# Graph network kernel: in three convolutions, the first tile of a pair is turned between the edges of the next two tiles

## What was changed

TensorE turns the first tile of the pair before right after the edges of the current first tile, ahead of the mix. The second tile is turned where both were, behind the edges of the current second tile. A new semaphore, `even_turned`, counts the first tile's turns. VectorE's sum of a first tile waits for it in place of `pair_turned`, and ScalarE's copy waits for both. For the last, single tile the new place raises both semaphores.

```diff
@@ in conv_sum (VectorE)
-                wait_pair(vec, pair_turned, pair_at(p, turned))
+                wait_pair(vec, pair_turned if i else even_turned, pair_at(p, turned))
@@ in conv_step (ScalarE)
                 if n(1):
                     c = s - 1
+                    act.wait_ge(even_turned, pair_at(p, c))
                     act.wait_ge(pair_turned, pair_at(p, c))
@@ in conv_step (TensorE)
+                def turn_tile(i):
+
+                    for k in range(K):
+                        f = i * F + k * P
+                        ins = turn(pair_turn_ps[:, f:f + P], pair_rows[:, i, k * P:(k + 1) * P])
+                    return ins
+
                 if n(0):
                     at = pair_range(TENSOR, s)
                     pe.wait_ge(sums_read, sums_at(p, s * 2 - 2))
                     conv_edges(p, s * 2, at[0], acc(s * 2, 0, F))
+                if n(1):
+                    c = s - 1
+                    pe.wait_ge(sums_read, sums_at(p, c * 2))
+
+                    wait_pair(pe, pair_cols, pair_at(p, c - 1))
+                    ins = turn_tile(0).then_inc(even_turned, 1)
+                    if n(1) == 1:
+                        pe.sem_inc(pair_turned, 1)
                 if n(2):
                     c = s - 2
                     pe.wait_ge(pair_cols, pair_at(p, c))
...
                 if n(0) > 1:
                     pe.wait_ge(sums_read, sums_at(p, s * 2 - 1))
                     conv_edges(p, s * 2 + 1, at[1], acc(s * 2 + 1, 0, F))
-                if n(1):
-                    c = s - 1
-                    pe.wait_ge(sums_read, sums_at(p, c * 2 + n(1) - 1))
-
-                    wait_pair(pe, pair_cols, pair_at(p, c - 1))
-                    for i in range(n(1)):
-                        for k in range(K):
-                            f = i * F + k * P
-                            ins = turn(pair_turn_ps[:, f:f + P], pair_rows[:, i, k * P:(k + 1) * P])
-                    ins.then_inc(pair_turned, 1)
+                if n(1) == 2:
+                    pe.wait_ge(sums_read, sums_at(p, s * 2 - 1))
+                    turn_tile(1).then_inc(pair_turned, 1)
```

More of the change, by code:

```diff
@@ L339, in build_gnn @@
         pair_turned, pair_cols, pair_mixed = (sem(f"pair_{k}") for k in ("turned", "cols", "mixed"))
+        even_turned = sem("even_turned")
         pair_normed, pair_neg, pair_elu, pair_done = (sem(f"pair_{k}") for k in ("normed", "neg", "elu", "done"))
```

## What the kernel has to compute

```python
def _gcn_conv(x, W, b, src, dst, norm, n_nodes):
    h = x @ W
    msg = h[src] * norm[:, None]
    out = jax.ops.segment_sum(msg, dst, num_segments=n_nodes)
    return out + b
...
for W, b, a, g, beta in layers:
    c = _gcn_conv(h, W, b, src, dst, norm, n_nodes)
    c = c * jax.nn.sigmoid(a)
    c = _layernorm(c, g, beta)
    h = jax.nn.elu(c)
return _gcn_conv(h, W3, b3, src, dst, norm, n_nodes)
```

## Baseline

| what | value |
|---|---|
| median of the runs | 6978.09 us |
| the profiled execution's own time | 6977.4 us |
| its span | 6975.5 us |
| TensorE matmuls busy | 4458.0 us (64%) |
| VectorE busy | 3753.2 us (54%) |
| ScalarE busy | 605.1 us (9%) |
| GpSimd busy | 4686.0 us (67%) |
| one gather (line 1201), 4704 in all | 986 ns mean, 4637.1 us |
| idle of GpSimd ahead of gathers | 2065.4 us |
| chain that ended last: GpSimd, TensorE, issue, VectorE | 33%, 21%, 19%, 16% |

### Profiler output for the unedited kernel

The page is one execution under the profiler, slowest core; times in us unless marked ns, Lnnn a source line. Parts: engine busy times, 40 slices in busy tenths (PEclk is TensorE's granted clock), DMA queues, the critical chain, the costliest instruction groups (busy, mean ns, idle before and its releaser), DMA issues.

```text
span 6975.5 us, 113242 instructions
## 1 busy us (share of the span) xinstructions
PE 4458.0 (64%) x22557; PEld 3667.0 (53%) x22656; DVE 3753.2 (54%) x10472; ACT 605.1 (9%) x1438; POOL 4686.0 (67%) x4897
## 2 busy tenths in 40 slices
PE   6455665566676566777445566667777766766666
PEld 4345554444554445555334444456666655565665
DVE  7234566224455123455223445678777767777776
ACT  0000000000000000000000001001122220111111
POOL 2777775777774777775577777677655537776552
PEclk9555666788888778888555677898888888888887
DMA  3111221333332333332111222455443325444332
GB/s 79 52 53 56 60 59 52 104 104 109 109 112 76 104 104 104 106 107 80 43 52 54 59 62 60 137 150 152 133 121 116 110 78 148 148 141 125 113 106 60
DMA packets 312599, 662.85 MB, mean 95 GB/s; under 512 B 85145, under 2 KB 134312, under 8 KB 312482
## 3 DMA queue, kind: packets, MB, share of 16 engines
q0 software_dynamic: 200704, 514.10, 25.4%
q1 hardware_dynamic: 64590, 111.62, 5.4%
q10 hardware_dynamic: 47188, 35.73, 1.6%
HBM read 625.40 MB, written 35.72 MB: 95 GB/s over the span
## 4 chain that ended last, share of the span: by engine, by line
POOL 33%; PE 21%; issue 19%; DVE 16%; DVEq 8%; DMA 2%; POOLq 1%; ACT 0%; SPq 0%; ACTq 0%
POOL ring L1201 33%; PE acc_ps L1561 8%; DVEq L366 4%; PE q_ps L1495 3%; PE acc_ps L1505 2%; DMA ring<-rows,idx_stage 2%; PE mix_pair_ps L1704 2%; DVE wide L795 2%; DVE dots L798 2%; PE bank L1455 1%; PE mix_pair_ps L1590 1%; DVE masks L607 1%; DVE msg L816 1%; DVE rows L763 1%; PE mix_pair_ps L1480 1%
## 5 line engine op out<-in xcount | busy, mean ns | idle before, releaser
L1201 POOL DMA_INDIRECT ring<-rows,idx_stage x4704 | 4637.1, 986 | 2065.4 <-issue 1675.9
L1561 PE MATMUL acc_ps<-ring,masks 128*128 x7808 | 2011.3, 422 | 1560.2 <-SPq L1117 1027.7
L1561 PEld LDWEIGHTS acc_ps<-ring,masks 128*128 128x128 f32 x7808 | 1596.1, 256 | 1943.0 <-issue 1796.8
L607 DVE SCALAR_TENSOR_TENSOR masks<-dst_f,neg_first,lane 128x256 f32<-128x256 f32 x1952 | 904.7, 484 | 2274.7 <-PE acc_ps L1561 1899.5
L1495 PE MATMUL q_ps<-own,conv_only 128*128 (+1 forms) x3904 | 635.9, 321 | 383.0 <-DVE conv_only L615 381.1
L1505 PE MATMUL acc_ps<-msg,masks 128*128 x3904 | 618.4, 306 | 374.1 <-DVE msg L816 372.4
L1495 PEld LDWEIGHTS q_ps<-own,conv_only 128*128 128x128 f32 x3904 | 579.5, 230 | 420.5 <-issue 414.1
L1505 PEld LDWEIGHTS acc_ps<-msg,masks 128*128 128x128 f32 x3904 | 546.2, 209 | 457.2 <-issue 454.6
L615 DVE TENSOR_SCALAR conv_only<-conv_only,node_id 128x512 f32 x488 | 244.5, 501 | 478.2 <-PE q_ps L1495 175.6
L629 DVE SCALAR_TENSOR_TENSOR masks<-dst_f,neg_first,lane 128x512 f32<-128x512 f32 x488 | 365.5, 749 | 23.0 <-issue 15.2
L798 DVE TENSOR_REDUCE dots<-wide 128x32 f32<-128x512 f32 x392 | 269.0, 686 | 13.4
(11 more groups left out here) (201 smaller groups left out, 3732.6 us busy)
## 6 DMA issues: line engine op xcount, KB each, us to landing
conv_only<-dst_rows SPq DMA_DIRECT2D x394, 256.0 KB, 3.4
ring<-rows,idx_stage POOLq DMA_INDIRECT x4704
rows<-own ACTq DMA_DIRECT2D x48, 256.0 KB
rows<-wide ACTq DMA_DIRECT2D x48, 256.0 KB
rows<-own ACTq DMA_DIRECT2D x26, 128.0 KB
rows<-own ACTq DMA_DIRECT2D x7, 448.0 KB
out<-own ACTq DMA_DIRECT2D x24, 128.0 KB
w_ff<-in_L_gnn_W SPq DMA_DIRECT2D x4, 256.0 KB
```

Of the source, the lines that this page charges most:

```text
L607: return vec.scalar_tensor_tensor(out=to, in0=dst_f[:, bass.ds(col + 2 * h, 2)].unsqueeze(2).broadcast_to([P, 2, P]), scalar=neg_first[:, ...
L1201: pool.indirect_dma_start(ring[:, j, 0:WIDTH[p]], None, tables[p][:, :], bass.IndirectOffsetOnAxis(ap=idx_stage[:, half, j:j + 1], axis=0) ...
L1561: ins = pe.matmul(to, masks[:, u, j, :], rhs, start=False, stop=final and j == GC - 1)
```

## A guess before measuring

In the three convolutions the prediction took the gathers to set the pace, at 1.25 us each. It summed 6978 - 6 (late pairs) + 1 (first convolution) + 1.3 (pass ends) = 6974 us, range 6959 to 6987 us.

## On the chip

The edit hardly moved the run time (-0.24%).

The change made the kernel faster by a quarter of a per cent: 6961.74 us (median of 24 runs, 6955.48 to 6970.9) against 6978.63 us for the kernel before on the same chips (24 runs, 6970.31 to 6985.69). The ratio is 0.9976, with a 95% interval of 0.9969 to 0.9982, so 16.9 us less. The profiled execution took 6959.13 us.

The account below looks back on a forecast made before the run.

Parts of the forecast that it names:

- the gathers hide the longer waits of early pairs: Early, dense pairs: waits for the turns are longer there, but gathers cover them, so no gain was counted.
- the change moves no gather: Gathers stay put; only work behind them and GpSimd's 61.83 us wait at a pass's end can change.
- late pairs save 0.25 us each, 6 us in all: Some 12 late, sparse pairs a pass: 0.78 us wait saved, 0.5 us added; 3 us each in second and third convolutions.
- way to the other side: Turns cost 0.9 us each time at TensorE's low clock, nothing hidden in 36 pairs: about 13 us lost, 6991 us.
- the first convolution loses 1 us: First convolution: the sum waits only 0.17 us, turns add about 0.25 us; 0.1 us lost a pair, 1 us.
- each pass's end loses 0.3 to 0.5 us: End of each pass: the moved turn delays the last mixes by 0.3 to 0.5 us, 1.3 us in all.
- Faster by over 0.2%: Whole kernel: the outcome that time falls by more than 0.2%, given a chance of 0.14.

## Review

### Why the time came out inside the range, but not for the reason forecast

**The main cause.** The gain is mainly a head start of 4 to 5 us in each of the three passes (24 full steps each, one pair of tiles to a step). VectorE gets it in the early steps, where the gathers still set the pace, and it stays to the pass's end. Before, VectorE's sum of a first tile waited there for TensorE's turns, and those for the last gathered group of the second tile: 2.77 us in the last such pair of the second convolution, up to 5.5 us in earlier ones. Some 11.4 us of norm, step head and masks hang on that sum, and TensorE waits for those masks. With the wait gone, the masks in that pair came 4.3 us earlier, and eleven pairs later the sum was still 4.4 us earlier. With the turns moved but that wait put back, the kernel took 6974.36 us (ratio 0.9993, 0.9984 to 1.0002), so the wait carries the gain. With the new place in steps 0 to 15 alone it took 6966.85 us, 11.0 of the whole 16.9 us, with the turns of the pairs from step 16 on in their old place. A smaller part, 4.6 us in the two traces, comes from the last steps of the second and third pass, where TensorE's clock was back sooner.

**That the gathers hide the longer waits of early pairs: wrong, and the step that failed.** The prediction saw those waits and gave them no worth, as GpSimd runs at its own pace there. That holds for a pair whose lead is taken back by the next wait for a gather. It fails for the last pairs ahead of the point where the loop falls behind the gathers. The backlog starts from where VectorE stands at that moment, and the next pass can't begin before all of it is served. This term was 0 in the sum. Up to step 16 it came to 11.4 us between the traces before and after, and up to step 22, with the first convolution's full lead, to 13.9 us. Over six profiled executions, three kernels in which the early sums wait for the second tile's turns and three in which they don't, the means up to step 16 differ by 15.7 us, some 2 us of it by the gathers' own pace.

**That the change moves no gather: not so at a pass's end.** Of GpSimd's time the prediction let the change touch only the wait of 61.83 us between the second pass's last gather and the next pass. That wait became 59.53 us, 2.3 us less. But the last gather itself started 4.2 us sooner behind the pass's first (1000.5 us in place of 1004.7 us), because late gathers no longer waited for ring slots that VectorE frees: 4.5 us of such waits of over 0.6 us before, none after. In the third convolution they went from 23.6 to 19.8 us.

**That late pairs save 0.25 us each, 6 us in all: the trade was seen, but mis-sized.** The prediction took 0.78 us of wait saved against 0.5 us for four turns. The stretch of TensorE that they lengthen grew by 0.83 us a step in the second convolution and by 0.86 us in the third instead, as it begins at the low clock behind a mask wait of 5.45 us. Four turns there took 0.86 us in one late step, and the four behind the second tile's edges 0.61 us, at the full clock. This is the price that the prediction kept for its way to the other side. It came true, but cancels against the wait and does not add to the time: steps 16 to 22 took 154.1 us before and 154.2 us after in the second convolution, and 163.2 us in both in the third.

The Trainium skill says on its page "TensorE: Matmul & The Clock Gate", in "Part 1: The HAM clock gate", that "the default state is throttled, and activity releases the throttle". The trace agrees: in step 23 of the second convolution the granted clock fell to its lower level within the 5.45 us in which TensorE stood idle, and was back at the full level while it worked (a mean of 0.50 from 2194.9 to 2201.7 us after the change). Eight edge matmuls took 3.78 us behind such a wait, and 1.99 us behind a wait of 2.06 us.

**That the first convolution loses 1 us: not borne out.** From first gather to first gather it went from 1063.4 to 1059.1 us. Its steps 16 to 22 took 150.4 to 153.5 us over the six profiled executions, in no order that follows the place of the turns.

**That each pass's end loses 0.3 to 0.5 us: wrong in sign.** The first convolution's end took 0.3 us more, but those of the second and third 2.0 and 2.8 us less. With the whole change in the last steps TensorE's clock fell 2.0 to 2.3 us into its mask wait in step 23 of the second convolution, and 4.8 us into it without. It also rose earlier, and the mix took 1.03 us and not 1.91 us. From the first tile's last group to the second tile's edges TensorE needed 5.89 to 6.02 us in that step of the second convolution in the three kernels with the whole change there, and 6.82 to 7.26 us in the three without. Step 23, from sum to sum, went from 25.77 to 24.24 us, which is most of that pass's 2.0 us.

**Why the range held.** Forecast were 6974 us and a range of 6959 to 6987 us. The terms were 6 us gained and 2.3 us lost. Between the two traces 13.9 us were gained up to step 22 as head start, and 4.6 us at the passes' ends, while the rest of the kernel gave 0.3 us back. The direction was right and the forecast 4 us a quarter of the 16.9 us that came. That the time lies in the range, 2.7 us above its lower end, is luck: no term of the sum leads there. "Faster by over 0.2%", given 0.14, is where the median lies, and the interval (0.9969 to 0.9982) reaches just past that bound.

**What stays open.** Why the clock fell earlier inside the wait of step 23, and came back earlier, is not shown. It did not with the turns moved and the sum's wait put back (it fell 4.8 us into the wait, and the mix took 1.91 us there too), so the place of the turns alone does not do it. Neither is it shown how the 16.9 us of the medians divide; the division is that of single executions. A kernel with a second buffer for the first tile's rows, which would take the wait away without moving a turn, was not tried on the chip.

### What to carry to other kernels

A stage paced by one engine can hide a wait in every step but the last one before the pace changes; the position that the other engines have at that point is carried through the whole backlog behind it. So look for the step at which the limiting wait changes, and price a saved wait there once for each pass, not once for each step. And cost work that is moved behind a long wait of TensorE at the low clock: here the same four turns took 0.86 us in place of 0.61 us, which used up a saved wait of 0.78 us.

### What the runs showed of the hardware

Waits of one and the same length can cost TensorE different amounts, by when its clock falls within them. In step 23 of the second convolution TensorE stood idle for 5.45 us before and after the change. Before, the granted clock fell to the lower level (1.2 of 2.4 GHz) 4.8 us into the wait, and 6.2 us of the work behind it ran at that level. After, it fell 2.0 us into the wait, and 3.4 us of work ran at that level. The eight matmuls right behind the wait took nearly the same (3.77 and 3.66 us); it is the next four of the mix that took 1.91 or 1.03 us. Over the six profiled executions this went by kernel: 2.0 to 2.3 us into the wait in the three with the whole change in the last steps, 4.8 us in the other three.
